# Linear attention of a two-layer network on eight cores: chunks of 64 tokens instead of 128

## The chip, the cores and the metric

The kernel runs on all eight cores of one Trainium2 chip. Each core computes one of the eight sequences (512 tokens by 128 features, fp32) from start to end; no core talks to another. The metric is the device time in microseconds of the slowest core. The kernel before took 345.0 us (median of three runs, 344.04 to 345.27).

## The reference, cut to what matters

The network adds six branches to `x`, one after the other: a ternary linear map, a phase memory with cumulative sums, the same linear map again, a softmax attention with a mixture of experts, a linear attention, and the softmax attention with experts again. The change is in the linear attention alone:

```python
B, L, D = X.shape                      # here X is the layer norm of x; L = 512, D = 128
H, d = q_norm_w.shape                  # 16 heads of 8 features
K = X.reshape(B, L, H, d)
Q = rms_norm_multihead((X @ Wq.T).reshape(B, L, H, d), q_norm_w)
V = rms_norm_multihead((X @ Wv.T).reshape(B, L, H, d), v_norm_w)
W = jnp.cumsum(jnp.einsum('blhd,blhe->blhde', K, V), axis=1)
out = jnp.einsum('blhd,blhde->blhe', Q, W).reshape(B, L, D)
x = x + out
```

A token's output is a sum over all tokens up to and including itself. That sum can be split: the tokens of its own chunk through a masked score matrix, and all earlier ones through a state of 8 by 8 numbers per head.

## The kernel before, in words

The program is a row of phases that follow each other, each a block in which every engine has its own list of instructions; engines meet through semaphores, and at the end of a phase all of them wait for each other. The phase before the linear attention is the first mixture of experts, the phase after it is the second softmax attention. Nothing but `phase_linear` is touched.

The 512 tokens are four tiles of 128 (`NT`). The phase computes the layer norm `y` (VectorE, GpSimd), turns it (TensorE, `li_turn`), copies it to `y_t` (ScalarE), multiplies it with the two weights (`li_qt_bank`, `li_av`, `li_val`), and sums squares per head (`sums`, L1765) for the rms norms; `inverse_root` is four small VectorE steps, once for the values and once for the queries. `q_own` (L1707) is four copies of the queries, each with the features of other heads set to zero.

The scores come in eight units of work, two for each tile (`scores(n)`, L1781). A unit is eight matmuls, each with 32 rows of `y_t` as weights (128 tokens) and 128 columns of `q_own`, in turns on two strips of 32 rows of the array. Six units are masked with the causal matrix by VectorE straight out of PSUM (`mask`, L1679), units 3 and 5 are copied by ScalarE (`take_plain`, L1731) and masked by GpSimd (L1622). `sum_state` (L1790) is six matmuls that give the state before tiles 1, 2 and 3; `own_blocks` (L1671) keeps the 8 by 8 blocks of each head.

`results(i)` adds the part from the state (L1801) and sixteen matmuls of 32 columns of values each (L1811), in turns on four strips of 32 columns. ScalarE copies the result (L1735), TensorE turns it (L1822), VectorE scales it and adds it to `x` (`store`, L1686 and L1689).

In fp32 each matmul shows as two passes in the trace. The order of the work on each engine is written out by hand at the end of its block; nothing sorts it. There are two score banks, so unit n waits until unit n-2 has been masked or copied. There are two result banks and two turned banks as well.

Of the kernel before, what the change touches and what calls it, by code (L numbers as in the profile page):

```python
# [1521 lines left out]
def phase_linear(nc, m, signal):  # L1522
# [10 lines left out]
    SHARE = tuple(n for n in range(UNITS) if n not in BY_POOL)  # L1533
    with ExitStack() as ctx:  # L1534
        def sb(name, shape, dt=F32):
            return ctx.enter_context(nc.sbuf_tensor("li_" + name, shape, dt))
# [6 lines left out]
        vt_bank, state_ps = av, val_ps  # L1543
# [21 lines left out]
        plain = sb("plain", [P, 2, 2, S])  # L1565
        masked = sb("masked", [P, UNITS, 2 * GH, P])
        factors = sb("factors", [P, NT, D])
        av_s = sb("av_s", [P, NT, P])
# [9 lines left out]
        y_done = signal("y", NT)  # L1578
        yt_ps = signal("yt_ps")
# [13 lines left out]
        state_sums = signal("state_sums")  # L1593
        state_done = signal("state")
# [3 lines left out]
        pool_mask = signal("pool_mask", len(BY_POOL))  # L1598
        av_ps = signal("av_ps", NT)
# [11 lines left out]
        def own_columns(i):  # L1611

            ap = m.v_blk[:, i, 0:1, 0:DH]
            return bass.AP(tensor=ap.tensor, offset=ap.offset, ap=[ap.ap[0], [HC, GH], [D + DH, GH], [1, DH]])

        @block.gpsimd
        def _(pool):
            def mask(n):

                k = BY_POOL.index(n)  # L1620
                pool.wait_ge(plain_done.sem, plain_done.at(k + 1))
                pool.tensor_tensor(masked[:, n, :, :], plain[:, k, :, :].rearrange("p b (j q) -> p (b j) q", q=P),  # L1622
                                   again(m.causal[:, :], 2 * GH), ALU.mult).then_inc(pool_mask.sem, 1)
# [12 lines left out]
            pool.tensor_tensor(factors[:, :, :].rearrange("p t (h d) -> p t h d", d=DH),  # L1636
                               again(m.norm_wv[:, :], NT).rearrange("p t (h d) -> p t h d", d=DH),
                               rr[:, QUERY, :, :].unsqueeze(3).to_broadcast([P, NT, H, DH]), ALU.mult)\
                .then_inc(factors_done.sem, 1)
            mask(BY_POOL[1])  # L1640

        @block.vector
        def _(dve):
# [24 lines left out]
            def own_blocks():  # L1668

                dve.wait_ge(state_sums.sem, state_sums.at())  # L1670
                dve.tensor_tensor(state[:, :, :].rearrange("p t (h d) -> p t h d", d=DH),  # L1671
                                  state_ps[:, 0:(NT - 1) * D].rearrange("p (t h d) -> p t h d", t=NT - 1, d=DH),
                                  m.head_cols_wq[:, :].unsqueeze(1).unsqueeze(3).to_broadcast([P, NT - 1, H, DH]),
                                  ALU.mult).then_inc(state_done.sem, 1)

            def mask(n):

                dve.wait_ge(s_ps.sem, s_ps.at(n + 1))
                dve.tensor_tensor(masked[:, n, :, :], score[n % 2][:, :, :].rearrange("p b (j q) -> p (b j) q", q=P),  # L1679
                                  again(m.causal[:, :], 2 * GH), ALU.mult).then_inc(mask_done.sem, 1)  # L1680
# [22 lines left out]

            dve.wait_ge(quads_done.sem, quads_done.at())
# [4 lines left out]
            norm_values(0)  # L1709
            norm_values(1)  # L1710
            mask(0)
            norm_values(2)
            norm_values(3)
            mask(1)
            mask(2)
            inverse_root(QUERY)
            own_blocks()
            mask(4)
            store(0)
            mask(6)  # L1720
            store(1)
            mask(7)
# [4 lines left out]
        def _(act):  # L1727
            def take_plain(n):

                act.wait_ge(s_ps.sem, s_ps.at(n + 1))  # L1730
                act.activation(plain[:, BY_POOL.index(n), :, :], score[n % 2][:, :, :], ACT.Copy).then_inc(plain_done.sem, 1)  # L1731
# [21 lines left out]
            take_plain(BY_POOL[0])  # L1753
            take_values(0)
            take_plain(BY_POOL[1])
            for i in range(1, NT):
                take_values(i)

        @block.tensor
        def _(pe):  # L1760
# [8 lines left out]
            def scores(n):  # L1769
# [8 lines left out]
                for j in range(GH):  # L1778
                    for place, r in enumerate(rows_of):
                        rows = slice(HC * r, HC * (r + 1))  # L1780
                        last = pe.matmul(score[n % 2][:, place, j * P:(j + 1) * P], y_t[rows, i * P:(i + 1) * P],  # L1781
                                         q_own[rows, j, i * P:(i + 1) * P], start=True, stop=True)
                last.then_inc(s_ps.sem, 1)

            def sum_state():

                pe.wait_ge(vn_done.sem, vn_done.at())
                for i in range(1, NT):
# [5 lines left out]
            def results(i):  # L1794

                out = av_bank[i % 2]
                if i >= 2:
                    pe.wait_ge(avs_done.sem, avs_done.at(i - 1))
                if i > 0:
                    pe.wait_ge(state_done.sem, state_done.at())  # L1800
                    pe.matmul(out[:, 0:P], state[:, i - 1, :], q_t[:, i * P:(i + 1) * P],  # L1801
                              start=True, stop=False)
# [5 lines left out]
                for j in range(GH):  # L1808
                    for r in range(NG):
                        rows = slice(HC * r, HC * (r + 1))  # L1810
                        last = pe.matmul(out[rows, 0:P], m.v_blk[:, i, j, rows],  # L1811
                                         masked[:, 2 * i + r // 2, GH * (r % 2) + j, :],
                                         start=(i == 0 and j == 0), stop=(j == GH - 1))
                last.then_inc(av_ps.sem, 1)
# [12 lines left out]
            last.then_inc(yt_ps.sem, 1)  # L1827
            pe.wait_ge(yt_done.sem, yt_done.at())
# [9 lines left out]
            scores(1)  # L1838
            scores(2)
            scores(3)  # L1840
            sum_state()
            results(0)
            scores(4)
            turn_results(0)
            scores(5)
            results(1)
            scores(6)
            turn_results(1)
            scores(7)
            results(2)  # L1850
            turn_results(2)
            results(3)
# [118 lines left out]
```

## Time and profile before

| | us |
|---|---|
| median of three runs | 345.0 |
| the profiled execution, its own time | 343.36 |
| span of its slowest core, first to last instruction | 341.4 |
| spans of the eight cores | 339.6 to 341.4 |
| linear attention on the slowest core | 182.3 to 215.0 of the span |

The profile page gives engine time over the whole span: TensorE 292.9 us (86%), VectorE 218.3, ScalarE 206.3, GpSimd 103.9. In a timeline row "idle before" is the time in which the engine had nothing running, with what ended it behind the arrow; a merged row stands for several instructions in a row (xN), from the first start to the last end. PEclk is the TensorE clock granted in a stretch, as a share of full speed: 1.00 is 2.4 GHz and 0.50 is 1.2 GHz.

### The profile page before, as it was taken

How to read it: one execution, taken by the hardware profiler on the slowest of the kernel's cores; microseconds unless marked ns; L12 is line 12 of the kernel's file. 1: busy time of each engine (PE TensorE's matmuls, PEld its weight loads, DVE VectorE, ACT ScalarE, POOL GpSimd, SP SyncE). 2: the span in 40 equal slices, each digit the busy share in tenths (PEclk: the TensorE clock that was granted, in tenths of full speed). 3: DMA queues.
4: the chain of work that ended last, by engine and by line, in shares of the span. 5: the costliest groups of instructions: out<-in, count | busy, mean ns of one | idle time of the engine just before them, and what ended most of it. 6: DMA issues, size and time to landing. Idle time of an engine off the chain costs nothing. (4 is left out here: it accounts for less than half of the span.)

```text
span 341.4 us, 6387 instructions; the slowest of 8 cores (339.6 to 341.4 us)
## 1 busy us (share of the span) xinstructions
PE 292.9 (86%) x2506; PEld 158.7 (47%) x2506; DVE 218.3 (64%) x494; ACT 206.3 (60%) x359; POOL 103.9 (30%) x150
## 2 busy tenths in 40 slices
PE   0667645999999998899995999799999998899995
PEld 0531523433233243477783797233232344377775
DVE  3787966379788214686566456469889404597554
ACT  1058100368798933999872211276889862899890
POOL 2582213959888003122122032501101001112211
PEclk9999555899999999999998669999999999999999
DMA  4449400000000000000000000000000000000001
GB/s 91 91 95 269 140 0 2 1 1 1 2 2 2 0 2 0 2 1 2 2 3 0 0 2 2 2 0 0 2 0 4 2 2 0 0 2 2 0 2 33
DMA packets 11948, 6.49 MB, mean 19 GB/s; under 512 B 3176, under 2 KB 10896, under 8 KB 11920
## 3 DMA queue, kind: packets, MB, share of 16 engines
q1 hardware_dynamic: 11920, 6.10, 7.0%
q8 instruction: 20, 0.33, 0.4%
q14 instruction: 8, 0.07, 0.1%
HBM read 5.83 MB, written 0.26 MB: 18 GB/s over the span
## 5 line engine op out<-in xcount | busy, mean ns | idle before, releaser
L992 DVE TENSOR_REDUCE s_mx<-s_raw 128x2 f32<-128x1024 f32 x64 | 75.5, 1219 | 12.5 <-PE s_raw L1138 12.1
L1066 ACT ACTIVATE s_prob<-s_low 128x512 f32<-128x512 f32 x128 | 67.4, 605 | 6.4 <-PE s_low L1171 5.9
L1332 DVE TENSOR_TENSOR e_h_lo<-e_h_full,e_h_hi 128x512 bf16<-128x512 f32 x48 | 32.7, 690 | 27.7 <-ACT e_h_full L1435 27.6
L1428 ACT ACTIVATE e_h_hi<-e_hid,m_b 128x512 bf16<-128x512 f32 x64 | 47.6, 743 | 4.0 <-PE e_hid L1454 2.5
L1435 ACT ACTIVATE e_h_full<-e_hid,m_b 128x512 f32<-128x512 f32 x64 | 47.6, 743 | 0.0
L1468 PE MATMUL e_yps<-m_w_hi,e_h_hi 128*128 128x128 bf16 x232 | 41.5, 219 | 1.0 <-POOL e_h_lo L1513 1.0
L1470 PE MATMUL e_yps<-m_w_hi,e_h_lo 128*128 128x128 bf16 x232 | 41.5, 219 | 0.0
L1469 PE MATMUL e_yps<-m_w_lo,e_h_hi 128*128 128x128 bf16 x232 | 41.5, 219 | 0.0
L1171 PE MATMUL s_low<-s_q,s_k 32*128 32x512 bf16 x128 | 38.7, 379 | 2.4 <-ACT s_q L1056 2.4
L1513 POOL TENSOR_TENSOR e_h_lo<-e_h_full,e_h_hi 128x512 bf16<-128x512 f32 x16 | 18.6, 1160 | 70.1 <-ACT e_h_full L1435 70.1
L1185 PE MATMUL s_av<-s_prob,m_v_wide 128*32 128x256 f32 x512 | 39.2, 389 | 0.8 <-ACT s_av_s L1071 0.6
L1138 PE MATMUL s_raw<-s_k,s_q 32*128 32x512 bf16 x128 | 30.2, 382 | 0.0
L1468 PEld LDWEIGHTS e_yps<-m_w_hi,e_h_hi 128*128 128x128 bf16 x232 | 22.7, 98 | 7.7 <-issue 2.1
L1452 PE MATMUL e_hid<-m_m_hi,m_w_hi 128*128 128x512 bf16 x64 | 24.3, 379 | 1.6 <-PEq L814 0.9
L1469 PEld LDWEIGHTS e_yps<-m_w_lo,e_h_hi 128*128 128x128 bf16 x232 | 22.7, 98 | 5.2
L1454 PE MATMUL e_hid<-m_m_lo,m_w_hi 128*128 128x512 bf16 x64 | 24.3, 379 | 0.0
L1453 PE MATMUL e_hid<-m_m_hi,m_w_lo 128*128 128x512 bf16 x64 | 24.2, 379 | 0.0
L1470 PEld LDWEIGHTS e_yps<-m_w_hi,e_h_lo 128*128 128x128 bf16 x232 | 22.7, 98 | 0.0
L1200 PE MATMUL s_low<-m_sel_q,m_ident_bf 128*128 128x512 bf16 x74 | 20.1, 403 | 1.8 <-PEq L1534 1.0
L923 POOL TENSOR_TENSOR s_rs<-s_va,m_half_pow 128x2 f32<-128x2 f32 (+1 forms) x10 | 7.6, 768 | 44.6 <-DVE s_va L1028 32.5
L1171 PEld LDWEIGHTS s_low<-s_q,s_k 32*128 32x128 bf16 x128 | 9.7, 91 | 24.7 <-ACT s_prob L1066 11.6
L946 POOL CAST m_m_split<-s_mx 128x8 bf16<-128x8 f32 x16 | 3.5, 218 | 54.4 <-DVE s_mx L992 54.4
(331 smaller groups left out, 526.0 us busy)
## 6 DMA issues: line engine op xcount, KB each, us to landing
w_raw<-in_L_ffn_W SPq DMA_DIRECT2D x16, 256.0 KB, 5.9
m_x<-in_L_attn_x SPq DMA_DIRECT2D x1, 256.0 KB, 3.0
mx_phases<-in_L_attn_pos_phases SPq DMA_DIRECT2D x1, 256.0 KB, 6.5
out_x<-m_x SPq DMA_DIRECT2D x1, 256.0 KB, 2.5
m_w_g<-in_L_attn_Wg SPq DMA_DIRECT2D x1, 128.0 KB, 3.4
mx_w_raw<-in_L_ffn_weight SPq DMA_DIRECT2D x1, 64.0 KB, 2.5
m_ffn_bias<-in_L_ffn_bias SPq DMA_DIRECT2D x1, 64.0 KB, 5.6
m_w_pv<-in_L_attn_Wpv SPq DMA_DIRECT2D x1, 64.0 KB, 3.3
```

Source lines behind the costliest of these rows:

```text
L992: dve.tensor_reduce(mx[:, i, h:h + 2], raw[raw_turn(m) % 2][:, :, :], AX.X, ALU.max, negate=True)\
L1066: act.activation(prob[:, prob_slot(g, i) + first + place, :], low[low_turn(m, place) % 3][:, :], ACT.Exp)\
L1138: last = pe.matmul(raw[turn % 2][:, place, :], q1[rows, g, i * P:(i + 1) * P], k1[rows, g, :], start=True, stop=True)
L1171: pe.matmul(low[turn % 3][:, :], k1[rows, g, i * P:(i + 1) * P], q2[rows, half % 2, :], start=True, stop=True).then_inc(s2_ps.sem, 1)
L1185: last = pe.matmul(av[HC * j:HC * (j + 1), queries], m.v_wide[:, i, GH * g + j, :], prob[:, prob_slot(g, i) + j, queries], start=(i == 0 a ...
L1332: dve.tensor_tensor(h_lo[:, e % SETS, c, :], h_full[:, c, :], h_hi[:, e % SETS, c, :], ALU.subtract)\
L1428: act.activation(h_hi[:, e % SETS, c, :], hid[n % 4][:, :], ACT.Gelu_apprx_tanh, bias=m.b1[:, e, c:c + 1])
L1435: act.activation(h_full[:, c, :], hid[n % 4][:, :], ACT.Gelu_apprx_tanh, bias=m.b1[:, e, c:c + 1]).then_inc(h_done.sem, 1)
L1452: pe.matmul(hid[n % 4][:, :], w_hi, high, start=True, stop=False)
L1468: pe.matmul(out, h_hi[:, e % SETS, c, tok], w_hi, start=(c == 0), stop=False)
L1469: pe.matmul(out, h_hi[:, e % SETS, c, tok], w_lo, start=False, stop=False)
L1470: last = pe.matmul(out, h_lo[:, e % SETS, c, tok], w_hi, start=False, stop=(c == NF - 1))
```

## The change

Each tile of 128 tokens is split into two chunks of 64 (`CHUNKS`).

- A score unit is now four matmuls in place of eight: for each chunk and each of the two row strips, 64 tokens of `y_t` against 256 columns (four copies of 64 queries). The chunk sets the half of the PSUM partitions. The unit's result is 128 by 512 in place of 128 by 1024, and so are the mask, the copy and GpSimd's mask. A small causal matrix is made by two copies of 64 by 64.
- `sum_state` has four more matmuls, the sum over the first 64 tokens of each tile. `own_blocks` has a second product, 128 by 512, in front of the old one.
- `results(i)` becomes `first_results(i)` (state part as before, then sixteen matmuls of 64 rows against 64 columns) and `second_results(i)` (a state part of 64 columns with the new state, sixteen more such matmuls). `first_results(0)` now waits for both states too.
- The order is another on TensorE, VectorE and ScalarE. TensorE starts the phase with nine bf16 matmuls of 512 columns that nothing reads, and runs three more between the turning of `y` and the first product (`keep_busy`).

TensorE, the head of the phase, before (`li_turn` holds the turned `y`, `li_av` the values):

```order
L1759 UNCONDITIONAL_BRANCH
L1826 MATMUL li_turn<-m_ident,li_y 128x128 x4
L1829 MATMUL li_qt_bank<-li_y_t,m_w_lin 128x512
L1830 MATMUL li_av<-li_y_t,m_w_lin 128x512
L1832 MATMUL li_val<-m_w_lin,li_y_t 128x128 x4
```

The same place now:

```order
L1771 UNCONDITIONAL_BRANCH
L1855 MATMUL li_score<-m_sel_q,m_ident_bf 128x512 x9
L1861 MATMUL li_turn<-m_ident,li_y 128x128 x4
L1855 MATMUL li_score<-m_sel_q,m_ident_bf 128x512 x3
L1865 MATMUL li_qt_bank<-li_y_t,m_w_lin 128x512
```

Twelve matmuls were added and none was moved.

TensorE from the second sum of squares to the second tile's results, before (L1781 scores, L1790 state sums, L1811 values, L1822 the turning, L1801 the state part):

```order
L1781 MATMUL li_score<-li_q_own,li_y_t 128x128 x24
L1790 MATMUL li_val<-m_v_blk,li_y 128x128 x6
L1811 MATMUL li_av<-li_masked,m_v_blk 32x128 x16
L1781 MATMUL li_score<-li_q_own,li_y_t 128x128 x8
L1822 MATMUL li_turn<-m_ident,li_av_s 128x128
L1781 MATMUL li_score<-li_q_own,li_y_t 128x128 x8
L1801 MATMUL li_val<-li_q_t,li_state 128x128
L1811 MATMUL li_val<-li_masked,m_v_blk 32x128 x16
```

And now (L1794 scores, L1802 and L1807 the two state sums, L1816 values, L1828 and L1840 the state parts, L1850 the turning):

```order
L1794 MATMUL li_score<-li_q_own,li_y_t 64x256 x4
L1802 MATMUL li_turn<-m_v_blk,li_y 128x128 x4
L1807 MATMUL li_val<-m_v_blk,li_y 128x128 x6
L1794 MATMUL li_score<-li_q_own,li_y_t 64x256 x12
L1816 MATMUL li_av<-li_masked,m_v_blk 32x64 x16
L1794 MATMUL li_score<-li_q_own,li_y_t 64x256 x4
L1840 MATMUL li_av<-li_q_t,li_first_state 128x64
L1816 MATMUL li_av<-li_masked,m_v_blk 32x64 x16
L1794 MATMUL li_score<-li_q_own,li_y_t 64x256 x4
L1828 MATMUL li_val<-li_q_t,li_state 128x128
L1816 MATMUL li_val<-li_masked,m_v_blk 32x64 x16
L1850 MATMUL li_turn<-m_ident,li_av_s 128x128
```

The state sums have moved ahead of score units 2 to 4, and a score unit stands between the two steps of tile 0.

VectorE between the value norms and the second mask of tile 2, as a piece of the difference:

```order
+L1671 TENSOR_TENSOR m_v_blk<-li_val,li_rr 128x4x4x8 x4
+L1687 TENSOR_TENSOR li_masked<-li_score,li_causal 128x512 x3
+L1679 TENSOR_TENSOR li_first_state<-li_turn,m_head_cols_wq 128x512
+L1679 TENSOR_TENSOR li_state<-li_val,m_head_cols_wq 128x384
+L1656 RECIPROCAL li_r<-li_root 128x64
+L1658 SCALAR_TENSOR_TENSOR li_r_sq<-li_r 128x64
+L1661 SCALAR_TENSOR_TENSOR li_r_ms<-li_qt_bank,li_r_sq 128x64
+L1664 SCALAR_TENSOR_TENSOR li_rr<-li_r_ms,li_r 128x64
+L1687 TENSOR_TENSOR li_masked<-li_score,li_causal 128x512 x2
```

All four value norms now stand ahead of the masks, and both states behind the third mask and ahead of the query norms.

The diff, cut to its core:

```diff
-        vt_bank, state_ps = av, val_ps
+        vt_bank, state_ps, first_ps = av, val_ps, turn_ps
...
-        masked = sb("masked", [P, UNITS, 2 * GH, P])
+        masked = sb("masked", [P, UNITS, 2 * GH, CH])
...
+                for n, (dst, src, tiles) in enumerate(((first_state, first_ps, NT), (state, state_ps, NT - 1))):
+                    dve.wait_ge(state_sums.sem, state_sums.at(n + 1))
+                    dve.tensor_tensor(dst[:, :, :].rearrange("p t (h d) -> p t h d", d=DH),
...
-            take_plain(BY_POOL[0])
-            take_values(0)
-            take_plain(BY_POOL[1])
-            for i in range(1, NT):
+            for n in BY_POOL:
+                take_plain(n)
+            for i in range(NT):
                 take_values(i)
...
-                for j in range(GH):
+                for tokens in CHUNKS:
                     for place, r in enumerate(rows_of):
                         rows = slice(HC * r, HC * (r + 1))
-                        last = pe.matmul(score[n % 2][:, place, j * P:(j + 1) * P], y_t[rows, i * P:(i + 1) * P],
-                                         q_own[rows, j, i * P:(i + 1) * P], start=True, stop=True)
+                        own = slice(i * P + tokens.start, i * P + tokens.stop)
+                        last = pe.matmul(score[n % 2][tokens, place, 0:GH * CH], y_t[rows, own], q_own[rows, :, own],
+                                         start=True, stop=True)
...
+                for i in range(NT):
+                    last = pe.matmul(first_ps[:, i * D:(i + 1) * D], y[CHUNKS[0], i, :], own_columns(i, CHUNKS[0]),
+                                     start=True, stop=True)
+                last.then_inc(state_sums.sem, 1)
...
+            def values_by(i, c):
+                for j in range(GH):
+                    for r in range(NG):
+                        rows = slice(HC * r, HC * (r + 1))
+                        last = pe.matmul(av_bank[i % 2][rows, CHUNKS[c]], m.v_blk[CHUNKS[c], i, j, rows],
+                                         masked[CHUNKS[c], 2 * i + r // 2, GH * (r % 2) + j, :],
...
+            def second_results(i):
+                pe.wait_ge(av_first.sem, av_first.at(i + 1))
+                pe.matmul(av_bank[i % 2][:, CHUNKS[1]], first_state[:, i, :], q_t[:, i * P + CH:(i + 1) * P],
+                          start=False, stop=False, skip_group_check=True)
+                values_by(i, 1).then_inc(av_ps.sem, 1)
...
+            def keep_busy(times):
+                for _ in range(times):
+                    pe.matmul(score[1][:, 1, :], m.ident_bf[:, :], m.sel_q[:, 0, :, :].rearrange("p g c -> p (g c)"),
+                              start=True, stop=True)
+            keep_busy(9)
```

## Rows read from the trace of the kernel before

**Rows 1.** The page: the span, and the granted TensorE clock in 40 slices

```profile
span 341.4 us, 6387 instructions; the slowest of 8 cores (339.6 to 341.4 us)
...
PEclk9999555899999999999998669999999999999999
```

**Rows 2.** Timeline, TensorE, linear attention: start us, us, engine, line, tiles, count [idle]

```profile
184.46 0.59 PE L1826 MATMUL li_turn<-m_ident,li_y 128*128 128x128 f32 x2 [2.83 <-DVE li_y L1701]
...
186.72 2.07 PE L1829 MATMUL li_qt_bank<-li_y_t,m_w_lin 128*128 128x512 f32 x2 [0.69 <-ACT li_y_t L1744]
...
192.00 1.10 PE L1765 MATMUL li_turn<-m_head_cols,li_sq 128*128 128x16 f32 x8
193.04 1.16 PE L1781 MATMUL li_score<-li_q_own,li_y_t 32*128 32x128 f32 x16
...
195.12 5.07 PE L1781 MATMUL li_score<-li_q_own,li_y_t 32*128 32x128 f32 x48
200.12 2.73 PE L1790 MATMUL li_val<-m_v_blk,li_y 128*128 128x128 f32 x12
202.79 1.08 PE L1811 MATMUL li_av<-li_masked,m_v_blk 128*32 128x128 f32 x32
203.80 1.16 PE L1781 MATMUL li_score<-li_q_own,li_y_t 32*128 32x128 f32 x16
204.89 0.33 PE L1822 MATMUL li_turn<-m_ident,li_av_s 128*128 128x128 f32 x1
205.15 1.16 PE L1781 MATMUL li_score<-li_q_own,li_y_t 32*128 32x128 f32 x16
206.24 0.49 PE L1801 MATMUL li_val<-li_q_t,li_state 128*128 128x128 f32 x2
206.66 1.08 PE L1811 MATMUL li_val<-li_masked,m_v_blk 128*32 128x128 f32 x32
...
212.50 1.08 PE L1811 MATMUL li_val<-li_masked,m_v_blk 128*32 128x128 f32 x32
```

**Rows 3.** Stretches of the phase: busy us of each engine, granted clock, DMA

```profile
184.00:186.00 2.00, 1.30 (x4) 0.60 (x4) 1.29 (x5) 0.00 (x0) 1.24 (x5) 0.86 0.00 0
194.00:196.00 2.00, 2.00 (x24) 1.85 (x23) 1.86 (x7) 0.32 (x1) 0.00 (x0) 0.92 0.00 0
186.00:202.80 16.80, 16.11 (x107) 13.31 (x106) 8.40 (x19) 3.94 (x7) 1.46 (x1) 0.61 0.00 1
202.80:215.10 12.30, 10.71 (x203) 8.50 (x202) 6.28 (x12) 2.13 (x5) 4.29 (x3) 1.00 0.00 1
216.00:218.00 2.00, 1.56 (x7) 0.56 (x5) 1.73 (x11) 0.00 (x0) 1.56 (x3) 1.00 0.00 0
```

**Rows 4.** Timeline, VectorE, linear attention

```profile
193.55 0.55 DVE L1649 RECIPROCAL li_r<-li_root 128x64 f32<-128x64 f32 x1 [2.34 <-ACT li_root L1739]
...
194.91 0.49 DVE L1664 TENSOR_TENSOR m_v_blk<-li_val,li_rr 128x128 f32<-128x128 f32 x2
...
198.71 1.23 DVE L1679 TENSOR_TENSOR li_masked<-li_score,m_causal 128x1024 f32<-128x1024 f32 x1 [0.66 <-PE li_score L1781]
...
202.90 0.56 DVE L1671 TENSOR_TENSOR li_state<-li_val,m_head_cols_wq 128x384 f32<-128x384 f32 x1 [1.72 <-PE li_val L1790]
...
214.74 0.29 DVE L1689 TENSOR_TENSOR m_x<-m_x,li_branch 128x128 f32<-128x128 f32 x1
```

**Rows 5.** Timeline, ScalarE, the first score copy

```profile
200.24 1.02 ACT L1731 ACTIVATE li_plain<-li_score 128x1024 f32<-128x1024 f32 x1 [4.69 <-PE li_score L1781]
```

**Rows 6.** Timeline, GpSimd, its first mask

```profile
201.34 2.37 POOL L1622 TENSOR_TENSOR li_masked<-li_plain,m_causal 128x1024 f32<-128x1024 f32 x1 [15.91 <-ACT li_plain L1731]
```

**Rows 7.** Timeline, TensorE, start of the softmax phase that follows

```profile
215.35 1.67 PE L1200 MATMUL s_low<-m_sel_q,m_ident_bf 128*128 128x512 bf16 x7 [1.04 <-PEq L1534]
...
219.72 1.13 PE L1210 MATMUL s_raw<-s_h_t,m_w_k 128*128 128x512 f32 x2
```

**Rows 8.** Timeline, TensorE, from 202.78 to 202.815 us only

```profile
202.79 0.32 PE L1811 MATMUL li_av<-li_masked,m_v_blk 128*32 128x128 f32 x4
```

More of the change, by code:

```diff
@@ L1533, in phase_linear @@
     SHARE = tuple(n for n in range(UNITS) if n not in BY_POOL)
+    CH = P // 2
+    CHUNKS = (slice(0, CH), slice(CH, P))
     with ExitStack() as ctx:
@@ L1578, in phase_linear @@
         y_done = signal("y", NT)
+        causal_done = signal("causal", 2)
         yt_ps = signal("yt_ps")
@@ L1592, in phase_linear @@
         vn_done = signal("vn", NT)
-        state_sums = signal("state_sums")
-        state_done = signal("state")
+        state_sums = signal("state_sums", 2)
+        state_done = signal("state", 2)
         s_ps = signal("s_ps", UNITS)
@@ L1787, in sum_state @@
                 pe.wait_ge(vn_done.sem, vn_done.at())
+                for i in range(NT):
+                    last = pe.matmul(first_ps[:, i * D:(i + 1) * D], y[CHUNKS[0], i, :], own_columns(i, CHUNKS[0]),
+                                     start=True, stop=True)
+                last.then_inc(state_sums.sem, 1)
                 for i in range(1, NT):
@@ L1792, in sum_state, with first_results @@
                 last.then_inc(state_sums.sem, 1)
-            def results(i):
-                out = av_bank[i % 2]
+            def values_by(i, c):
[4 more added lines that the diff above has]
+                                         masked[CHUNKS[c], 2 * i + r // 2, GH * (r % 2) + j, :],
+                                         start=(i == 0 and c == 0 and j == 0), stop=(j == GH - 1),
+                                         skip_group_check=True)
+                return last
+            def first_results(i):
+                pe.wait_ge(state_done.sem, state_done.at())
                 if i >= 2:
@@ L1799, in results @@
                 if i > 0:
-                    pe.wait_ge(state_done.sem, state_done.at())
-                    pe.matmul(out[:, 0:P], state[:, i - 1, :], q_t[:, i * P:(i + 1) * P],
-                              start=True, stop=False)
+                    pe.matmul(av_bank[i % 2][:, 0:P], state[:, i - 1, :], q_t[:, i * P:(i + 1) * P],
+                              start=True, stop=False, skip_group_check=True)
                 for n in (2 * i, 2 * i + 1):
@@ L1807, in results @@
                         pe.wait_ge(pool_mask.sem, pool_mask.at(BY_POOL.index(n) + 1))
[L1808 to L1814, printed above, removed]
+                values_by(i, 0).then_inc(av_first.sem, 1)
+            def second_results(i):
[3 more added lines that the diff above has]
+                values_by(i, 1).then_inc(av_ps.sem, 1)
             def turn_results(i):
@@ L1827, in _ @@
             last.then_inc(yt_ps.sem, 1)
+            keep_busy(3)
             pe.wait_ge(yt_done.sem, yt_done.at())
@@ L1838, in _ @@
             scores(1)
+            sum_state()
             scores(2)
             scores(3)
-            sum_state()
-            results(0)
             scores(4)
+            first_results(0)
+            scores(5)
+            second_results(0)
+            scores(6)
+            first_results(1)
             turn_results(0)
-            scores(5)
-            results(1)
-            scores(6)
+            second_results(1)
+            scores(7)
+            first_results(2)
             turn_results(1)
-            scores(7)
-            results(2)
+            second_results(2)
+            first_results(3)
             turn_results(2)
-            results(3)
+            second_results(3)
             turn_results(3)
```

45 lines of the change are left out of this document (25 added, 20 removed).

## The prediction, made before the changed kernel was run

> **What bounds the kernel now.** I read the page first: 341.4 us of span, and a granted clock at half in slices 5 to 7 and below full again in slices 22 to 24 (digits 8, 6, 6), each slice 8.5 us [rows 1]. Slices 22 to 24 hold the linear attention (182.3 to 215.0) but for its end, the only phase that changes. Next I read its timeline on TensorE and on VectorE, and last the clock in stretches. From the first product (186.72) to the last values (212.50) TensorE has hardly a gap [rows 2]: between 186.0 and 202.8 it is busy for 16.11 of 16.80 us, VectorE for 8.40, ScalarE for 3.94, GpSimd for 1.46 [rows 3]. So TensorE bounds the phase, and what an edit is worth is its time there. But in those 16.8 us the mean granted clock is 0.61, and in the following 12.3 us it is 1.00 [rows 3]. There are two low stretches. The first begins between 184 and 186 (0.86), after TensorE had stood idle for 2.83 us waiting for `y` [rows 2, 3]. The second begins between 194 and 196 (0.92), although TensorE is busy for 2.00 of 2.00 us there; what it had run are passes of 16 columns (sums of squares) and score passes on 32 rows [rows 2, 3]. At the end of the phase nothing is late but the chain behind the last values: they stand until 212.50 + 1.01 = 213.51 (a block of values takes 203.80 - 202.79 = 1.01), and the last add ends at 214.74 + 0.29 = 215.03, a tail of 1.52 [rows 2, 4].
>
> **Part 1, the head.** Nine matmuls of 128x512 bf16 fill the wait for `y`. Seven of the same kind take 1.67 us in the next phase, first start to last end, and there the granted clock stays at 1.00 across the same wait [rows 3, 7]. Nine take 1.67 x 9 / 7 = 2.1; from 182.3 that ends at 184.4, just ahead of `y` at 184.46. Cost nothing, with no slack: if they started 0.3 later, everything behind would be 0.3 late. The three others take about 0.7, in a gap of 0.69 [rows 2]; again nothing. What they may bring: the three products from 186.72 to 192.00 take 5.28 us at half clock. A two-pass product of 512 columns takes 2.07 at half and 1.13 at full clock, 0.94 apart [rows 2, 7]; the third product is eight passes of 128 columns, as many columns as two of 512. Three times 0.94, less some overhead, is 2.4 to 2.8. I take 2.4: the sums of squares start at 189.6.
>
> **Part 2, up to the states.** At full clock a block of sums takes 193.04 - 192.00 = 1.04. A score unit takes 203.80 to 204.89 = 1.09 now [rows 2]. That is 16 passes of 128 columns on two strips at a time, so each strip does 8 passes in 1.09, some 0.11 a pass with 0.2 for the start and the change to the next kind of work. The new unit has 8 passes of 256 columns on four pieces of the array (two strips of rows, two halves of the columns). The trace shows no such piece work; the bounds are 0.5 (all four side by side: two passes of 0.22 and the ends) and 1.09 (two side by side, no gain). I take 0.57, because the value matmuls do run on four strips: four of them start within 0.02 us [rows 8]. Then the two blocks of sums and units 0 and 1 end at 189.6 + 2 x 1.04 + 2 x 0.57 = 192.8. VectorE is slower here: from the end of the first sums (190.64) 0.5 for the root as now (193.04 to 193.55), 1.36 for the inverse root (193.55 to 194.91), and 0.94 for four value norms (two take 0.49, and all four now stand ahead of the masks) [rows 2, 4]. The state sums start at 193.45, and TensorE waits 0.6.
>
> The state sums were 12 passes in 202.79 - 200.12 = 2.67, at half clock: 0.22 a pass [rows 2]. They are 20 now: 2.6 at full clock (0.13 a pass: a block of sums, eight full-height passes, takes 1.04), 4.4 at half. I expect the second low stretch to come still, since what stood before it (two blocks of sums, one score unit) is unchanged, but to come earlier and to end in the dense state sums, as now. So I take half of the difference, 0.9, and they end at 193.45 + 2.6 + 0.9 = 196.95.
>
> Unit 2 takes 0.57 more. A mask of 1024 columns takes 1.23 and a product of 384 takes 0.56 [rows 4]: 1.05 ns a column and 0.16 fixed, so 0.70 for 512, 0.62 between starts. Mask 2 and the two states stand in a row on VectorE: 0.12 to start, 0.62, 0.62 and 0.50. The added wait of `first_results(0)` for both states ends at 196.95 + 0.57 + 1.86 = 199.4, where results started at 202.79 before. TensorE has done units 3 and 4 by 198.7 and stands idle for the rest; units 5 to 7 are queued behind. This wait costs some 0.7 and is in the sum. The query norms behind the states end 1.3 later, at 200.7; mask 4, then needed by unit 6, is done by 201.4, so there is little room. **Gain so far: 3.4.**
>
> **Part 3, results.** A block of values is 32 passes of 128 columns in 1.01. Each half step is 32 passes of 64 columns on 64 rows. Bounds: 0.5 (columns alone, half of 1.01) and 1.01 (as long per instruction as now). The columns of a pass go from 0.11 to 0.057 in each strip, eight in a row, and the ends stay: 0.57. The old state part takes 206.66 - 206.24 = 0.42; the new one, two passes of 64 columns with weights as wide, between 0.2 and 0.42, I take 0.36. The turning takes 205.15 - 204.89 = 0.26 [rows 2]. TensorE from the first results to the last: 8 x 0.57 + 3 score units x 0.57 + 4 x 0.36 + 3 x 0.42 + 3 x 0.26 = 4.56 + 1.71 + 1.44 + 1.26 + 0.78 = 9.75. Add the tail of 1.52: 11.3, against 215.03 - 202.79 = 12.24 before. **Gain: 1.0.** The parts in it: eight half steps in place of four blocks +0.5, four new state parts +1.4, one score unit fewer in this stretch and three shorter ones -2.7, and the short waits for copies before -0.3.
>
> The Trainium skill speaks against this part: "TensorE: Matmul & The Clock Gate", section Back-to-back issue gap, has a floor of 25 ns between the starts of two matmuls however few the columns are. By it a half step would be at least 0.8, eight of them 1.8 us more, and the gain in all 2.2 in place of 4.0. The row of four starts within 0.02 us speaks against the rule where the matmuls are on different strips [rows 8].
>
> ScalarE copies 512 columns in place of 1024 (1.02 now [rows 5]) and GpSimd masks 512 (2.37 now, so about 1.2 [rows 6]): both shorter and hidden under TensorE. GpSimd's second mask waits behind `factors` and is needed only by tile 2. The two small causal copies run while VectorE waits for the queries.
>
> **Sum.** 3.4 + 1.0 = 4.4. I take off 0.4 for the waits I haven't seen and because the slowest core decides, and the eight are not at the same place when the clock changes: 4.0. The profiled execution took 343.36 with a span of 341.4, so its span becomes 337.4 and its own time 339.4. The median is 345.0, 1.6 above that execution; from it the same sum gives 341.0. If the clock stayed full throughout, 0.9 more: 340.1.
>
> **Rival 1, slower: the clock falls in the results and stays down.** Now those 12.3 us are at 1.00, with full-height passes of 128 columns [rows 3]. The new ones fill half the rows and half the columns, with narrower bits between, and the trace has shown that a busy TensorE doing narrow passes can lose its clock [rows 3]. If it falls before the first results and no dense work follows, each piece goes to about its half-clock price: passes double and ends stay, so 1.0 a half step, 0.98 a score unit, 0.62 and 0.72 for the state parts, 0.45 for turning. That is 8.0 + 2.9 + 2.5 + 2.2 + 1.4 = 17.0 in place of 9.75: 7.2 more, 2.8 slower than before. The next phase then starts low too; its first products gain 0.94 each, 1 to 3 us in all: 345.0 + 2.8 + 1 to 3, so 349 to 351, or 348 if the next phase loses nothing. If the fall comes in the second half of the results, half of the 7.2 goes and it ends about level, 344 to 345. It decides from the point where over half of the results are at 0.50. The Trainium skill ("TensorE: Matmul & The Clock Gate", What's actually happening) lets the clock follow how busy TensorE has been, by which a gapless results stretch would be safe; the row at 194 us, busy throughout and falling, is against reading it so.
>
> **Rival 2: the narrow pieces don't run side by side, or go by instruction.** Score units at 1.09 (0.52 more; three in part 3 and three on the path of part 2: 3.1) or half steps at 0.8 to 1.0 (1.8 to 3.4 more). The gain is 0.6 to 2.2: 342.8 to 344.4.
>
> **Rival 3: the head's matmuls don't hold the clock.** Part 1's 2.4 goes and nothing else: 343.4. Against it is the next phase, where the like do hold it [rows 3].
>
> **Chances.** Forecast (one low stretch or none, 339.5 to 342.3) 0.50. Rival 1 0.26: 0.16 at 348 to 351, 0.10 about level. Rival 2 0.16, half of it over the line of 0.5% (1.7 us, about what a measurement of this kernel tells from no change). Rival 3 0.08, at that line, counted half as faster. Faster: 0.50 + 0.08 + 0.04 = 0.62. Same: 0.10 + 0.08 + 0.04 = 0.22, and slower 0.16. The range leaves out the forecast's low end and the worse half of rival 1, 0.05 and 0.08: 339.2 to 349.0; the forecast's own 339.5 to 342.3.
>
> **What would show it.** PEclk 1.00 from 184 to 190: part 1 right. A score unit of about 0.6 between starts, a half step of about 0.6: parts 2 and 3 right; 1.0 for either is rival 2. First results at 199 to 200 of the span, the phase's last add at 210 to 211. PEclk of 0.50 anywhere behind 200 us is rival 1, and would make the forecast wrong; so would another wait for VectorE, above all ahead of score unit 6.

## The result and the profile after

The changed kernel took 348.49 us (median of 4 runs, 347.74 to 349.15) against 344.9 before: a ratio of 1.0093, with a 95% interval of 1.0060 to 1.0125. It is slower by 3.6 us where 4.0 us of gain were forecast. The time lies at the upper end of the range, where the first rival stood.

| | before | after |
|---|---|---|
| profiled execution, its own time, us | 343.36 | 347.74 |
| span of the slowest core, us | 341.4 | 345.7 |
| spans of the eight cores, us | 339.6 to 341.4 | 339.6 to 345.7 |
| linear attention on the slowest core, us | 182.3 to 215.0 | 182.7 to 219.3 |
| TensorE busy, us | 292.9 | 295.9 |

The page of the changed kernel answers to [rows 1]: first the span, then the granted TensorE clock in 40 slices of 8.6 us.

```profile
span 345.7 us, 6544 instructions; the slowest of 8 cores (339.6 to 345.7 us)
...
PEclk9999555899999999999999655599999999999999
```

Before, three slices read 8, 6, 6. Now four read 6, 5, 5, 5. On this core the phase is at half clock from its first third to its end, and the next one starts so. The cores are no longer alike:

```profile
core 0: 345.7 us, clock 0.916
core 1: 339.6 us, clock 0.930
...
core 5: 340.7 us, clock 0.935
```

The cores with the shortest spans have the highest mean clocks. So I read two of them side by side. First TensorE's timeline on core 0, the slowest, as in [rows 2]; L1794 are score units, L1802 and L1807 the state sums, L1816 the half steps, L1840 and L1828 the state parts.

```profile
186.92 1.12 PE L1865 MATMUL li_qt_bank<-li_y_t,m_w_lin 128*128 128x512 f32 x2
...
189.63 1.02 PE L1777 MATMUL li_turn<-m_head_cols,li_sq 128*128 128x16 f32 x8
190.58 0.66 PE L1794 MATMUL li_score<-li_q_own,li_y_t 32*64 32x256 f32 x8
...
193.40 2.07 PE L1802 MATMUL li_turn<-m_v_blk,li_y 64*128 64x128 f32 x8 [0.57 <-DVE m_v_blk L1671]
195.41 2.93 PE L1807 MATMUL li_val<-m_v_blk,li_y 128*128 128x128 f32 x12
198.26 1.16 PE L1794 MATMUL li_score<-li_q_own,li_y_t 32*64 32x256 f32 x16
...
201.27 1.08 PE L1816 MATMUL li_av<-li_masked,m_v_blk 64*32 64x64 f32 x32
202.28 1.13 PE L1794 MATMUL li_score<-li_q_own,li_y_t 32*64 32x256 f32 x8
203.34 0.69 PE L1840 MATMUL li_av<-li_q_t,li_first_state 128*128 128x64 f32 x2
203.95 1.08 PE L1816 MATMUL li_av<-li_masked,m_v_blk 64*32 64x64 f32 x32
204.96 1.13 PE L1794 MATMUL li_score<-li_q_own,li_y_t 32*64 32x256 f32 x8
206.02 0.80 PE L1828 MATMUL li_val<-li_q_t,li_state 128*128 128x128 f32 x2
206.75 1.08 PE L1816 MATMUL li_val<-li_masked,m_v_blk 64*32 64x64 f32 x32
...
216.63 1.08 PE L1816 MATMUL li_val<-li_masked,m_v_blk 64*32 64x64 f32 x32
...
224.53 1.09 PE L1210 MATMUL s_raw<-s_h_t,m_w_k 128*128 128x512 f32 x2
```

Next the same view on core 5.

```profile
188.91 1.03 PE L1777 MATMUL li_turn<-m_head_cols,li_sq 128*128 128x16 f32 x8
...
192.70 1.16 PE L1802 MATMUL li_turn<-m_v_blk,li_y 64*128 64x128 f32 x8 [0.58 <-DVE m_v_blk L1671]
193.78 1.60 PE L1807 MATMUL li_val<-m_v_blk,li_y 128*128 128x128 f32 x12
195.32 0.69 PE L1794 MATMUL li_score<-li_q_own,li_y_t 32*64 32x256 f32 x16
196.79 0.66 PE L1794 MATMUL li_score<-li_q_own,li_y_t 32*64 32x256 f32 x8 [0.79 <-DVE li_masked L1687]
197.85 0.65 PE L1816 MATMUL li_av<-li_masked,m_v_blk 64*32 64x64 f32 x32 [0.40 <-DVE li_state L1679]
198.43 0.66 PE L1794 MATMUL li_score<-li_q_own,li_y_t 32*64 32x256 f32 x8
199.02 0.43 PE L1840 MATMUL li_av<-li_q_t,li_first_state 128*128 128x64 f32 x2
199.39 0.65 PE L1816 MATMUL li_av<-li_masked,m_v_blk 64*32 64x64 f32 x32
...
200.56 0.49 PE L1828 MATMUL li_val<-li_q_t,li_state 128*128 128x128 f32 x2
200.98 0.65 PE L1816 MATMUL li_val<-li_masked,m_v_blk 64*32 64x64 f32 x32
```

The order is the same and the prices are not. A half step takes 204.96 - 203.95 = 1.01 on core 0 and 198.43 - 197.85 = 0.58 on core 5; a score unit 1.06 and 0.59; the state sums 2.01 + 2.85 and 1.08 + 1.54. The clock in stretches says why (TensorE's busy time is the second number, the granted clock the third from the right). Core 0:

```profile
192.00:194.00 2.00, 1.43 (x14) 0.95 (x14) 1.93 (x8) 0.31 (x1) 0.00 (x0) 0.80 0.00 0
...
196.00:198.00 2.00, 2.00 (x11) 2.00 (x10) 0.00 (x0) 0.00 (x0) 0.00 (x0) 0.50 0.00 0
...
203.00:215.00 12.00, 12.00 (x202) 8.28 (x202) 2.60 (x7) 1.43 (x4) 1.87 (x2) 0.50 0.01 3
...
222.00:224.00 2.00, 2.00 (x8) 1.29 (x7) 0.60 (x2) 0.34 (x1) 2.00 (x3) 0.52 0.00 0
```

And core 5:

```profile
197.80:208.00 10.20, 9.75 (x298) 7.10 (x298) 4.87 (x13) 1.71 (x5) 2.65 (x3) 1.00 0.01 3
```

On core 0 the clock falls between 192 and 194 (0.80 over 2 us is 1.2 us at full, so at 193.2) and comes back only at 223.9, in the next phase. In between TensorE was busy for 12.00 of 12.00 us at a clock of 0.50. On core 5 the same instructions ran at 1.00. Seven of the eight cores were at half clock in all or most of the results (three of them fell within the first 2 us of the results); before, none was ([rows 3] for the slowest core, 1.00 behind 202.8).

VectorE ends the phase with its last add, as in [rows 4]. Core 0, then core 5:

```profile
219.02 0.29 DVE L1699 TENSOR_TENSOR m_x<-m_x,li_branch 128x128 f32<-128x128 f32 x1
```

```profile
208.69 0.29 DVE L1699 TENSOR_TENSOR m_x<-m_x,li_branch 128x128 f32<-128x128 f32 x1
```

Core 5 ends the phase 10.3 us ahead of core 0, and yet its span is only 5.0 us shorter. In the softmax attention behind it its clock fell once more, from 269.8 to 280.1 us, and from its last add to its end it took 131.7 us where core 0 took 126.4:

```profile
270.00:280.00 10.00, 10.00 (x71) 3.31 (x71) 0.55 (x2) 3.04 (x6) 0.00 (x0) 0.50 0.00 0
```

So the spans of the cores understate what the clock in this phase is worth: core 1, the shortest at 339.6, was low from 196.5 to 217.0, through nearly all its results, and not again later.

Where the time went, slowest core against slowest core. To the first sums of squares: 192.00 - 182.34 = 9.66 before, 189.63 - 182.67 = 6.96 now, a gain of 2.7. From there to the first results: 10.79 before, 11.64 now, a loss of 0.85. The results to the last add: 12.24 before, 219.31 - 201.27 = 18.04 now, a loss of 5.8. Together 3.95 lost; the phase also starts 0.33 later in this execution, and the two sums are the 4.3 between the spans. The next phase takes 4.69 up to its first product (L1210) before [rows 7] and 5.22 now, a loss of 0.5, but it does not reach the end: from the last add to the end of the span both take 126.4.

Five of the medians below (342.17, 350.05, 352.02, 341.67 and 343.62) hold disturbed runs, which their ratios leave out.

### The profile page after: what moved, and what is told of

The parts are those of the page before. It is cut to its first block and busy times, and to the rows that moved or that the text cites. A ratio compares the mean times of both kernels' runs of the same rounds, so it can differ in the third digit from the quotient of the medians.

```text
span 345.7 us, 6544 instructions; the slowest of 8 cores (339.6 to 345.7 us)
## 1 busy us (share of the span) xinstructions
PE 295.9 (86%) x2565; PEld 159.7 (46%) x2598; DVE 216.2 (63%) x497; ACT 205.5 (59%) x359; POOL 102.0 (29%) x150
## 5 line engine op out<-in xcount | busy, mean ns | idle before, releaser
L1332 DVE TENSOR_TENSOR e_h_lo<-e_h_full,e_h_hi 128x512 bf16<-128x512 f32 x48 | 32.7, 691 | 27.7 <-ACT e_h_full L1435 27.6
L1453 PE MATMUL e_hid<-m_m_hi,m_w_lo 128*128 128x512 bf16 x62 | 23.5, 379 | 0.6
L1200 PE MATMUL s_low<-m_sel_q,m_ident_bf 128*128 128x512 bf16 x70 | 20.9, 432 | 2.8 <-PEq L1536 1.4
L1452 PE MATMUL e_hid<-m_m_hi,m_w_hi 128*128 128x512 bf16 x52 | 19.7, 380 | 1.6 <-PEq L814 0.9
```

The lines of the kernel that those rows point to most:

```text
L1332: dve.tensor_tensor(h_lo[:, e % SETS, c, :], h_full[:, c, :], h_hi[:, e % SETS, c, :], ALU.subtract)\
L1453: pe.matmul(hid[n % 4][:, :], w_lo, high, start=False, stop=False)
```

## The experiments

My theory was that the clock is lost because the passes are small: half and quarter heights, few columns. The rivals were that TensorE's short idle times lose it, and that the chunks cost by themselves. Every ratio below is against the kernel before, run beside it on the same chip (345.1, 345.6 and 345.1 us in the three groups). "Filler" is a bf16 matmul of 512 columns that nothing reads, as in the head.

**The head alone**, put into the kernel before:

```diff
+            keep_busy(9)
             (turning of y)
+            keep_busy(3)
```

> The kernel before with the twelve wide matmuls at the head of the phase and nothing else of the change. Theory A (the clock decides; the head itself is a gain): the granted clock is 1.00 from the start of the phase to the sums of squares, the three products take 2.9 us instead of 5.3, then one low stretch as before. 1.5 to 3 us faster than before: 342.0 to 343.5. Theory B (the head is what spoils it: it uses up what keeps the clock up and the clock then falls earlier and stays down): a fall right behind the products and low until the state sums or longer, 345 or slower. Theory C (the loss of the change lies in the new waits and extra instructions, not in the clock): the head has no say in it, 343.5 as well, but then the same gain must be missing in the kernel without the head.

342.94 us, ratio 0.9935 (0.9900 to 0.9969): 2.2 us faster. All eight cores still have one low stretch, which begins between 191 and 196 us and ends between 199 and 205, ahead of most of the results. So the head is a gain, about as large as its term of 2.4, and the rest of the change costs 5.5 us.

**The change without the head:**

```diff
-            keep_busy(9)
-            keep_busy(3)
```

> The changed kernel without its twelve wide matmuls at the head. Theory A: two low stretches return at the head and behind it, and whether the clock is full in the results differs from core to core; the slowest core has it low in the results: 347 to 351, no better than the changed kernel. Theory B: without the head the clock is up in time for the results, as it was in the kernel before: 343 to 345. Theory C: the loss stays as it is and 2.4 us come on top: 350 to 351.

350.68 us, ratio 1.0148 (1.0105 to 1.0191), 2.2 us slower than with the head by the medians, though the two intervals overlap. Of its cores, 1 and 6 kept the clock at 1.00 through the results and have spans of 341.9 and 342.3; the slowest was at 0.50 there and has 349.0. The same instructions end the phase 12 us apart (last adds at 210.2 and 210.7 against 222.6); the spans are 7 apart because cores 1 and 6 fell again at about 271, as core 5 did above.

**Fillers between the small passes.** Eight full fillers in the changed kernel, up to the first results and none in them:

```diff
+            def fill(bank, times):
+                for _ in range(times):
+                    pe.matmul(bank, m.ident_bf[:, :], m.sel_q[:, 0, :, :].rearrange("p g c -> p (g c)"),
+                              start=True, stop=True)
...
+            fill(av[:, :], 1)      # behind the first sums of squares
+            fill(av[:, :], 1)      # behind score unit 0
+            fill(av[:, :], 2)      # behind unit 1
+            fill(av[:, :], 3)      # behind unit 3
+            fill(av[:, :], 1)      # behind unit 4
```

> The changed kernel with eight more wide matmuls (128x512 bf16, 0.216 us each at full clock, read by nobody): one behind the first sums of squares, one behind score unit 0, two behind unit 1, three behind unit 3, one behind unit 4. Most of them stand where the tensor engine waited at full clock (0.57, 0.79 and 0.40 us). Theory A: the clock stays at 1.00 through the whole phase or falls only briefly, the results run at 0.58 a half step, and the phase takes 27.5 us instead of 32.7: 4 to 5 us faster than before, 340 to 341. Theories B and C: the clock is not what matters, eight more matmuls make it slower than the changed kernel: 348.5 to 350.

342.17 us, ratio 0.9921 (0.9890 to 0.9953): some 6 us faster than the changed kernel, by work added. The rows on core 3 from the first sums to the first results:

```profile
187.72 1.03 PE L1777 MATMUL li_turn<-m_head_cols,li_sq 128*128 128x16 f32 x8
...
196.89 0.65 PE L1816 MATMUL li_av<-li_masked,m_v_blk 64*32 64x64 f32 x32
```

**The same eight fillers, as long but small**: the same places and 512 columns each, on 32 rows and 32 columns of weights.

```diff
-                    pe.matmul(bank, m.ident_bf[:, :], m.sel_q[:, 0, :, :].rearrange("p g c -> p (g c)"),
+                    pe.matmul(bank[0:32, :], m.ident_bf[0:32, 0:32], m.sel_q[0:32, 0, :, :].rearrange("p g c -> p (g c)"),
```

> The same eight extra matmuls at the same places and of the same length (512 columns), but on 32 rows and 32 columns of the array in place of 128 and 128. Theory A, if it is the part of the array in use that holds the clock: the engine is as busy as in the kernel with wide ones, but the clock falls as in the changed kernel: 348 to 349.5. Rival (being busy is enough, the gaps of 0.4 to 0.8 us were what lost the clock): as fast as with wide ones, 340 to 341.5.

350.05 us, ratio 1.0117 (1.0074 to 1.0160). Both close the same gaps; with the small ones one core of eight held the clock through the results, with the full ones all did.

**Which side of the array it is.** Two fillers of a quarter of the array each. The tall one has all 128 rows and 32 columns of weights, the flat one 32 rows and all 128 columns:

```diff
 tall
+                    pe.matmul(bank[0:32, :], m.ident_bf[:, 0:32], m.sel_q[:, 0, :, :].rearrange("p g c -> p (g c)"),
 flat
+                    pe.matmul(bank, m.ident_bf[0:32, :], m.sel_q[0:32, 0, :, :].rearrange("p g c -> p (g c)"),
```

> The changed kernel with the eight fillers at the same five places as in the two filler kernels before, same 512 columns, now on all 128 rows but only 32 columns of weights: a quarter of the array. Theory A (what holds the clock is how much of the array the passes use, rows times columns of weights): it behaves like the 32 by 32 fillers, the clock falls near 192 us on most cores, 347 to 350. Theory B (only the rows count, the side on which data enters): it behaves like the full fillers, clock 1.00 through the results, 341 to 343.

> The counterpart: eight fillers at the same places, 512 columns, on 32 rows and all 128 columns of weights, again a quarter of the array. Theory A (rows times columns): as the 32 by 32 fillers, 347 to 350. Theory C (only the columns of weights count): as the full fillers, 341 to 343. If both of this pair come out fast, what counts is neither side alone and theory A falls.

Tall: 342.75 us, ratio 0.9937 (0.9907 to 0.9968). Flat: 350.78 us, ratio 1.0155 (1.0083 to 1.0226). So the area of the array, theory A, falls: the two have the same. In these fillers the rows on which data streams in counted far more than the columns of weights. One stretch of 14 us of each of the four filler kernels, ahead of and in the results; the labels of the columns are those of [rows 3]. Full fillers (core 3):

```profile
191.00:205.00 14.00, 13.89 (x300) 9.04 (x296) 7.67 (x19) 2.06 (x6) 3.57 (x3) 1.00 0.02 4
```

32 by 32 (core 2, the slowest):

```profile
193.00:207.00 14.00, 14.00 (x121) 7.84 (x125) 4.75 (x10) 1.44 (x3) 2.62 (x3) 0.50 0.01 1
```

Tall (core 3):

```profile
191.00:205.00 14.00, 13.88 (x313) 9.36 (x311) 6.84 (x16) 2.04 (x5) 3.57 (x3) 1.00 0.01 4
```

Flat (core 7, the slowest):

```profile
192.00:206.00 14.00, 14.00 (x110) 7.80 (x113) 5.22 (x13) 1.51 (x3) 2.34 (x2) 0.50 0.00 1
```

All four are busy for 13.88 us or more of 14. With small and flat fillers TensorE was never idle, at half clock. (The counts of passes, 121 and 110 against 300 and 313, are not of the same work: at full clock the stretch reaches further into the results, where the passes are short.)

Half clock can close gaps by itself (12.00 of 12.00 us on core 0 of the changed kernel, 9.75 of 10.20 on core 5), so the stretch ahead of the fall matters too. With 32 by 32 fillers core 2 fell at 191.9, with flat ones core 7 at 191.5. Ahead of that both were busy for 4.00 of 4.00 us, at full clock:

```profile
187.00:191.00 4.00, 4.00 (x29) 2.68 (x27) 1.95 (x5) 2.00 (x4) 0.00 (x0) 1.00 0.00 0
```

```profile
187.00:191.00 4.00, 4.00 (x30) 2.66 (x28) 2.45 (x6) 2.00 (x4) 0.00 (x0) 1.00 0.00 0
```

With full fillers the eight cores have 3.84 to 4.00 in the same 4 us, and none fell before its last results. In the results no core of the full and of the tall kernel was low, all eight of the flat one and seven of the 32 by 32 one. The tall kernel is not quite the full one: five of its eight cores had a short low stretch ahead of the results (from 191 to 196 us, to 198 to 203), none of the full one's.

**Fillers in the results only**, eight full ones ahead of the last three score units:

```diff
+                if n >= 5:
+                    fill(score[n % 2][:, 1, :], (3, 3, 2)[n - 5])
```

> The changed kernel with eight wide matmuls more, all of them among the results (three ahead of score unit 5, three ahead of 6, two ahead of 7) and none by the sums of squares. Theory A: the clock has fallen before they come, they are too few to bring it back, and they run at half clock, 0.43 us each: 349 to 352. Rival (eight wide matmuls anywhere in the phase bring it back): 341 to 344.

352.02 us, ratio 1.0207 (1.0160 to 1.0255), the slowest of all. On core 0:

```profile
201.00:212.00 11.00, 10.33 (x149) 5.83 (x141) 2.48 (x7) 1.15 (x3) 2.35 (x2) 0.50 0.01 1
```

On five of the eight cores the clock was down when the first filler ran. There they raised nothing and cost their own time at half clock; on core 0 three of them take 206.97 - 205.58 = 1.39, 0.46 each:

```profile
205.58 1.46 PE L1857 MATMUL li_score<-m_sel_q,m_ident_bf 128*128 128x512 bf16 x3
206.97 1.13 PE L1796 MATMUL li_score<-li_q_own,li_y_t 32*64 32x256 f32 x8
```

On the other three (5, 6 and 7) the first fillers ran at full clock, and it fell within 0.1 us behind them all the same, on core 5 at 201.5:

```profile
200.73 0.82 PE L1857 MATMUL li_score<-m_sel_q,m_ident_bf 128*128 128x512 bf16 x3
201.49 1.13 PE L1796 MATMUL li_score<-li_q_own,li_y_t 32*64 32x256 f32 x8
```

So three right ahead of a fall did not hold it, while eight spread from the first sums on did.

**The end of the phase.** With full fillers the clock is held through the results and falls between 206 and 211 us on every core, with the next phase's start behind it. So I added five fillers around the last turning to the kernel with eight full ones:

```diff
+            fill(score[0][:, 1, :], 2)
             (last turning)
+            fill(score[0][:, 1, :], 3)
```

> The changed kernel with the eight wide matmuls that held the clock up to the results, and five more at the end of the phase, two while the last result is copied (0.40 us of waiting) and three behind the last turning. Without these five the clock fell at the very end and the next phase began at half clock. Theory A: the next phase begins at 1.00, its first products take 1.1 and not 2 us; 1 to 2 us faster than with eight alone: 339.5 to 341.5. Rival (the next phase hides a low start behind its other engines): no change against eight alone, 342.

341.67 us, ratio 0.9858 (0.9810 to 0.9906). Its interval and that of the eight fillers overlap, so the timing does not show a gain. The traces show a small one: from the last add to the end the eight cores take 125.8 to 126.0 us here, and 125.9 to 127.1 with eight fillers alone (128.6 on core 3, which fell again at 269.0). Then two more, one behind the first sums and one ahead of score unit 6:

```diff
-            fill(av[:, :], 1)
+            fill(av[:, :], 2)
...
+            pe.wait_ge(mask_done.sem, mask_done.at(SHARE.index(4) + 1))
+            fill(score[0][:, 1, :], 1)
```

> As the one with eight and five, and two wide matmuls more where nothing waits: one behind the first sums of squares, one ahead of score unit 6. Theory A: if some cores still lose the clock within the results in some executions, the two pay for themselves and the spread of the times shrinks: 340 to 341.5. If the clock holds without them, they cost their own time, 0.4 us, and nothing more.

339.95 us (339.79 to 341.05), ratio 0.9853 (0.9816 to 0.9889). This is the lowest median of all and beats both kernels, 5 us faster than before and some 8.5 faster than the change as given; its interval overlaps that of the kernel with eight and five fillers, and ends just below that of the eight alone. Seven of its eight cores are at 1.00 from the start to the end of the phase. Its row for the next phase's first matmuls on core 3:

```profile
210.69 1.67 PE L1200 MATMUL s_low<-m_sel_q,m_ident_bf 128*128 128x512 bf16 x7 [0.40 <-PEq L1536]
```

On core 3 of the kernel without the five at the end they take 3.14:

```profile
208.34 3.14 PE L1200 MATMUL s_low<-m_sel_q,m_ident_bf 128*128 128x512 bf16 x7 [1.04 <-PEq L1536]
```

**The old chunks with the clock held**: the kernel before with the head, seven fillers among its sums and scores, and five at the end.

```diff
+            fill(av[:, :], 2)      # behind the first sums; then 1, 2, 1 and 1 further on
...
+            fill(score[0][:, 1, :], 2)
+            fill(score[0][:, 1, :], 3)
```

> The old chunks of 128 tokens in the old order, with the twelve wide matmuls at the head, seven more between the sums of squares and score unit 2 (two behind the first sums, one behind unit 0, two behind the second sums, one behind unit 1, one behind unit 2) and five at the end of the phase (two and three around the last turning). It asks what the chunks themselves are worth once the clock is held. Theory A with the measured prices (chunks save about 1 us at full clock): the clock is 1.00 throughout, about 4 us faster than before, 340.5 to 342, and within 1 us of the changed kernel with its clock held. Rival (the new chunks are a gain of 3 us or more by themselves, and only the clock hid it): 3 us slower than the changed kernel with its clock held, 343.5 or more.

343.62 us, ratio 0.9896 (0.9841 to 0.9951), the clock at 1.00 through the phase on all eight cores. Its interval and that of the best version (0.9853) overlap, so the timing alone doesn't tell them apart. The traces give an order of size: from the head's first matmul to the last turning it takes 211.90 - 184.27 = 27.6 us here (core 4) and 209.32 - 182.59 = 26.7 in the best version (core 3), so the chunks of 64 may be worth 0.9 us at a clock that is held. The rows, two of core 4 here and then two of core 3 of the best version:

```profile
184.27 2.10 PE L1833 MATMUL li_score<-m_sel_q,m_ident_bf 128*128 128x512 bf16 x9 [0.71 <-PEq L1264]
...
211.90 0.33 PE L1822 MATMUL li_qt_bank<-m_ident,li_av_s 128*128 128x128 f32 x1
```

```profile
182.59 2.10 PE L1861 MATMUL li_score<-m_sel_q,m_ident_bf 128*128 128x512 bf16 x9 [0.71 <-PEq L1264]
...
209.32 0.33 PE L1850 MATMUL li_qt_bank<-m_ident,li_av_s 128*128 128x128 f32 x1
```

Most of the 5 us comes from the clock.

## Why the prediction was wrong

**Part 1, the head: right.** Forecast 2.4, measured 2.7 in the trace, and about 2.2 by either experiment. The first sums start at 189.63, where 189.6 was forecast. The products ran at full clock (186.92 to 187.88 is 0.96).

**Part 2: the term that failed first is the clock's.** The prediction took one low stretch that costs 0.9, because it would come earlier and "end in the dense state sums, as now". On core 0 it came as early as that, 193.2, but did not end there: the state sums ran wholly at half clock, 4.86 us, and the clock stayed down for 31 us. From the first sums to the first results it took 11.64 where 199.4 - 189.6 = 9.8 was forecast, 1.8 more. The argument was by likeness with before, where the slowest core's stretch had ended in them or just behind. Cores 2 and 4 did go that way (back at full from 197.2 and 198.4) and then fell again in the results, at 200.6 and 201.8. I had treated the place of one fall as the open question, and not whether what followed was able to bring the clock back. At full clock the part was sized well: 197.85 - 188.91 = 8.94 on core 5, where the forecast without the low stretch is 199.4 - 189.6 - 0.9 = 8.9. The wait for `m_v_blk` was 0.57 to 0.58 (0.6 forecast). What was foreseen as one wait of 0.7 was two: 0.79 for the mask ahead of unit 4 and 0.40 for the states.

**Part 3: the step that failed is "results at full clock".** The pieces were sized right at either clock:

| from start to next start, us | forecast, full | core 5 | rival 1, half | core 0 |
|---|---|---|---|---|
| half step | 0.57 | 0.58 | 1.0 | 1.01 |
| score unit | 0.57 | 0.59 | 0.98 | 1.06 |
| new state part (L1840) | 0.36 | 0.37 | 0.62 | 0.61 |
| old state part (L1828) | 0.42 | 0.42 | 0.72 | 0.73 |
| first results to the last add | 11.3 | 11.1 | 18.5 | 18.0 |

The sum for the results missed by 6.8 us on the slowest core because it stood in the wrong column. Rows that spoke against it had been read: TensorE busy for 2.00 of 2.00 us and falling behind passes of 16 columns and of 32 rows [rows 3]. They were used to price rival 1, but its chance was put at 0.26, since the old results had held their clock. Those are passes on 128 rows, the new ones are on 64, the score units around them on 32. The old results with the head alone were reached by a clock that came back on all eight cores (199 to 205 us); in the changed kernel no core whose clock had fallen had it back for all of the results. The new order and the heights of the passes changed together, and no run changes one without the other, so which of them keeps the clock from coming back stays open.

The Trainium skill ("TensorE: Matmul & The Clock Gate", What's actually happening) lets the clock follow how busy TensorE has been. Going by busy time, the 32 by 32 fillers would have held it as the full ones did. TensorE was busy for 4.00 of 4.00 us with them, lost its clock 0.9 us later, and was at 0.50 while busy for 14.00 of 14.00. The measurement decides here: in these runs being busy did not hold the clock, and the rows of the fillers made the difference.

**Rival 1 was it**: the fall ahead of the first results (on four cores, core 0 among them), the price of the pieces, and the next phase starting low. Its sum of 17.0 came out as 217.64 - 201.27 = 16.4, mostly because a turning takes 0.26 and not 0.45 (207.76 to 208.02 on core 0). Its total, 348 with no loss in the next phase and 349 to 351 with one, lies close to the measured 348.5, in part by luck: its 2.8 us became 4.3 between the spans, and not by the next phase, which cost nothing in the end, but by the 1.8 of part 2.

**Rival 2 fell.** Score units and half steps do run side by side: 0.59 and 0.58. The 32 passes of a half step start 0.58 / 32 = 18 ns apart. The Trainium skill (same page, Back-to-back issue gap) has a floor of 25 ns between starts, by which eight of them would have been at least 0.8 each; core 5 shows 0.58, so the measurement decides, and the floor does not hold for these passes on different parts of the array.

**Rival 3 fell**: the head held the clock until 190.3 us or later on every core.

**The slack of 0.4 for unlike cores was the wrong kind of term.** At full and at half clock the results alone differ by 7 us (11.1 and 18.0), and which of the two a core gets is settled by a fall at a place that differs from core to core. With eight cores and the slowest deciding, one core that falls is enough.

## What to carry to other kernels

Cutting matmuls to fewer rows or columns saves time only while the clock stays up: before it is priced at full clock, read the granted clock where the kernel before runs passes of the same kind, and take the slowest core's case. Where small passes follow each other, a few full-height fillers spread over the stretch ahead of the fall can pay for themselves many times (eight bought 6 us; up to the first results they cost 0.2, 196.89 - 187.72 = 9.17 with them and 8.94 without, at full clock); small fillers, and fillers at or behind the fall, did not pay here. Test such a change with the clock held on both sides, or the clock is most of what is measured. And follow the clock to the end of the program: a core that held it through these results lost it again some 60 us later and gave back 5 us.

## What the runs showed of the hardware

- Without a single idle moment in 14 us TensorE was granted half its clock (with the 32 by 32 and the flat fillers), while most of what it did in them was on 32 or 64 rows. Fillers of the same length and count held the clock through the results with 128 rows (342.2 and 342.8 us, with 128 and with 32 columns of weights), and did not with 32 rows (350.1 and 350.8, with 32 and with 128).
- A clock that is down can stay down through work at which another core keeps it up: on core 0 through the dense state sums and all the results, to the next phase (193.2 to 223.9), while core 5 did the same at 1.00. On cores 2 and 4 it came back at 197.2 and 198.4 and fell again at 200.6 and 201.8.
- Four matmuls on two strips of rows and two halves of the columns run side by side: a score unit of eight passes of 256 columns takes 0.59 us, where the old one of sixteen passes of 128 took 1.09.
